# Layer 2 attention of a four-layer model: values read in array quarters, rope rows of two heads side by side, and the projection of a tile placed behind the scores of the next

### Which function is being tuned?

```python
def _L2_xattn_ref(q, kv, seg_id, W_kvc, W_dq, W_uq, W_qr, W_uk, W_kr, W_uv, W_o):
    H, HD = (16, 128)
    KVC, QC, R = (64, 96, 64)
    ...
    kv_c = kv @ W_kvc
    q_c = q @ W_dq
    q_nope = (q_c @ W_uq).reshape(b, lq, H, HD).transpose(0, 2, 1, 3)
    q_rope = (q_c @ W_qr).reshape(b, lq, H, R).transpose(0, 2, 1, 3)
    k_nope = (kv_c @ W_uk).reshape(b, lk, H, HD)
    v = (kv_c @ W_uv).reshape(b, lk, H, HD)
    k_rope = kv_c @ W_kr
    q_rope = _rope(q_rope, lq)
    k_rope = _rope(k_rope, lk)
    scores = (jnp.einsum('bhqd,bkhd->bhqk', q_nope, k_nope) + jnp.einsum('bhqr,bkr->bhqk', q_rope, k_rope)) * scale
    scores = jnp.where(good[:, None, :, :], scores, NEG)
    attn = jax.nn.softmax(scores, axis=-1)
    out = jnp.einsum('bhqk,bkhd->bqhd', attn, v).reshape(b, lq, H * HD)
    return out @ W_o
```

### What does the change do?

Queries: weights are reordered so that matmuls 0 to 7 give the latent rows of two heads on 128 partitions, and matmuls 8 to 15 the rope rows of two heads. Each rope operation of VectorE and GpSimd covers 128 partitions (64 for the crossed halves) where it covered 64 (32), and there are half as many. The sign of the sine moves from the table into an operation. Scores: one matmul of full contraction per head and sequence becomes two parts that accumulate: the latent part in quarters of the array (32 matmuls, 64 rows by 64 columns of weights, 64 columns moving), in two passes with the row halves exchanged, and a rope part for head pairs (16 matmuls, 128 by 64, 128 moving) against a key tile with zero blocks. ScalarE makes both key tiles in place of GpSimd. Reading: four matmuls through the block-diagonal weight (128 by 128, 256 moving) become 16 in array quarters (64 by 64, 128 moving). Order on TensorE: after reading tile t come the scores of t + 1, then the projection of t, the queries of t + 2 and the transposes of t + 3. VectorE's order follows: the rope and the softmax of t + 1, then the residual addition of t.

```diff
+    put("cos", np.concatenate([cos] * 4))
+    put("sin", np.concatenate([sin] * 4))
     i = np.arange(P)
     put("before", (i[:, None] < i[None, :]).astype(np.float32))
...
-            act.mul(c.wq[:, :, KVC:P], wqr, scale)
+            act.mul(c.wq[:, H2 // 2:H2, :].rearrange("p h n -> p (h n)"), wqr.rearrange("p h n -> p (h n)"), scale)
             act.wait_ge(s["l_pre"], 1)
             for n in range(2):
-                act.mul(c.wq[:, 8 * n:8 * n + 8, 0:KVC],
-                        c.bank[6 + n][0:QC, :].rearrange("p (h n) -> p h n", h=8), scale)
+                act.mul(c.wq[:, 4 * n:4 * n + 4, :].rearrange("p h n -> p (h n)"), c.bank[6 + n][0:QC, :], scale)
...
-        q = sb("q_l", [P, LANES, H2, P]); rot = sb("rot_l", [P, LANES, H2, P])
-        key = sb("key_l", [P, LANES, P]); kv2 = sb("kv2", [P, LANES, 2, P])
+        q = sb("q_l", [P, LANES, HP, P]); qa = sb("qa_l", [P, LANES, HP, P]); rot = sb("rot_l", [P, LANES, HP, P])
+        key = sb("key_l", [P, LANES, P]); key_r = sb("key_r_l", [P, LANES, 2, 2, S]); kv2 = sb("kv2", [P, LANES, 2, P])
...
+        def side(n):
+            return slice(64 * n, 64 * n + 64)
+
+        def place(h):
+
+
+            return 4 * (h % 2) + 2 * (h // 2 % 2) + h % 8 // 4
...
             def rope_add(t, j):
-                pool.wait_ge(s["key_ready"], ready(t))
                 pool.wait_ge(s["prob_ready"], halves(t - 1, 1))
-                for m in range(4):
-                    pool.wait_ge(s["rope_done"], quarters(t, m))
-                    nc.gpsimd.tensor_tensor(q[64:P, j, four(m), :], q[64:P, j, four(m), :], rot[64:P, j, four(m), :],
+                for m in range(2):
+                    pool.wait_ge(s["rope_done"], halves(t, m))
+                    nc.gpsimd.tensor_tensor(q[:, j, four(m), :], q[:, j, four(m), :], rot[:, j, four(m), :],
                                             ALU.add).then_inc(s["rope_added"], 1)
 
...
             def queries(t, j):
                 pe.wait_ge(s["qc_copied"], ready(t))
-                pe.wait_ge(s["x_done"], freed(t))
                 for h in range(H2):
+                    if h == HP:
+                        last.then_inc(s["qa_ready"], 1)
+                        pe.wait_ge(s["x_done"], freed(t))
                     last = nc.tensor.matmul(bank(j, h // 4)[:, (h % 4) * P:(h % 4 + 1) * P], wq[:, h, :],
                                             qcT[:, j, :], start=True, stop=True)
                 last.then_inc(s["q_ready"], 1)
@@ -1959,57 +1954,89 @@
                 pe.wait_ge(s["kv_ready"], ready(t))
                 for n in range(2):
                     pe.wait_ge(s["turned_copied"], halves(t, n))
+                    settle(pe, s["read_passed"])
                     for b in range(2):
-                        last = nc.tensor.matmul(bank(j, n)[:, b * D:(b + 1) * D], kv2[:, j, b, :],
-                                                scT[:, j, four(n), 64 * b:64 * b + 64], start=True, stop=True)
-                    last.then_inc(s["read_ready"], 1)
+                        for col in range(2):
+                            for row in range(2):
+                                m = 4 * n + 2 * col
+                                out = bank(j, row)[side(col), n * D:(n + 1) * D].rearrange("p (i k q) -> p i k q", i=2, k=2)
+                                last = nc.tensor.matmul(out[:, :, b, :], kv2[side(row), j, b, side(col)],
+                                                        scT[side(row), j, m:m + 2, side(b)], start=True, stop=True)
+                                if (n, b, col) == (1, 1, 1):
+                                    last.then_inc(s["read_ready"], 1)
 
             def project(t, j):
-                for n in range(2):
-                    pe.wait_ge(s["read_copied"], halves(t, n))
-                    for hp in range(4 * n, 4 * n + 4):
+                for row in range(2):
+                    pe.wait_ge(s["read_copied"], halves(t, row))
+                    for hp in (2 * row, 2 * row + 1, 4 + 2 * row, 5 + 2 * row):
                         last = nc.tensor.matmul(bank(j, 2)[:, 0:D], rd[:, j, hp, :], wvo[:, hp, :],
                                                 start=(hp == 0), stop=(hp == HP - 1))
                 last.then_inc(s["out_ready"], 1)
 
-            def scores(t, j):
-                pe.wait_ge(s["nope_copied"], ready(t))
-                pe.wait_ge(s["key_ready"], ready(t))
-                for h in range(H2):
-                    if h % 4 == 0:
-                        pe.wait_ge(s["rope_added"], quarters(t, h // 4))
-                    for b in range(2):
-                        r = slice(64 * b, 64 * b + 64)
-                        last = nc.tensor.matmul(bank(j, h // 8)[r, (h % 8) * S:(h % 8 + 1) * S],
-                                                q[:, j, h, r], key[:, j, r], start=True, stop=True)
-                    if h % 8 == 7:
-                        last.then_inc(s["scores_ready"], 1)
-
-            def step(t, j, left=3):
-
-                if left > 1:
-                    queries(t + 1, 1 - j)
-                if left > 2:
-                    features(t + 2, j)
+            def latent_scores(t, j, swap):
+
+                if swap == 0:
+                    pe.wait_ge(s["nope_copied"], ready(t))
+                    pe.wait_ge(s["key_ready"], ready(t))
+                else:
+                    pe.wait_ge(s["abs_done"], 4 * ready(t))
+                settle(pe, s["abs_passed"])
+                for n in range(4):
+                    for row in range(2):
+                        m = row ^ swap
+                        hp = 4 * m + n
+                        at = place(2 * hp + row) * S
+                        for b in range(2):
+                            last = nc.tensor.matmul(bank(j, m)[side(b), at:at + S], qa[side(row), j, hp, side(b)],
+                                                    key[side(row), j, side(b)], start=(swap == 0 and n == 0), stop=False,
+                                                    skip_group_check=True)
+                            if (swap, n) == (0, 3):
+                                last.then_inc(s["abs_done"], 1)
+
+            def rope_scores(t, j):
+                for m in range(2):
+                    pe.wait_ge(s["rope_added"], halves(t, m))
+                    for n in range(4):
+                        hp = 4 * m + n
+                        for b in range(2):
+                            pair = bank(j, m)[side(b), :].rearrange("p (c k n) -> p k c n", c=2, k=4)[:, place(2 * hp), :, :]
+                            last = nc.tensor.matmul(pair, q[:, j, hp, side(b)], key_r[:, j, b, :, :],
+                                                    start=False, stop=True, skip_group_check=True)
+                    last.then_inc(s["scores_ready"], 1)
+
+            def step(t, j, left=4):
+
                 turn(t, j, 0)
                 if left > 2:
                     compress(t + 2, j)
                     pe.wait_ge(s["qc_copied"], ready(t + 2))
                 turn(t, j, 1)
                 read(t, j)
+                if left > 1:
+                    latent_scores(t + 1, 1 - j, 0)
+                    latent_scores(t + 1, 1 - j, 1)
+                    rope_scores(t + 1, 1 - j)
                 project(t, j)
-                if left > 1:
-                    scores(t + 1, 1 - j)
+                if left > 2:
+                    queries(t + 2, j)
+                if left > 3:
+                    features(t + 3, 1 - j)
 
             for t in range(2):
                 features(t, t)
             for t in range(2):
                 compress(t, t)
             queries(0, 0)
-            scores(0, 0)
-            with pe.Fori(0, NT // 2 - 1) as i:
+            latent_scores(0, 0, 0)
+            latent_scores(0, 0, 1)
+            rope_scores(0, 0)
+            queries(1, 1)
+            features(2, 0)
+            with pe.Fori(0, NT // 2 - 2) as i:
                 step(2 * i, 0)
                 step(2 * i + 1, 1)
+            step(NT - 4, 0)
+            step(NT - 3, 1, 3)
             step(NT - 2, 0, 2)
             step(NT - 1, 1, 1)
...
 
@@ -2049,18 +2076,32 @@
 
             def read(t, j):
                 act.wait_ge(s["out_ready"], freed(t))
+                act.wait_ge(s["read_ready"], halves(t, 1))
+                for row in range(2):
+                    pairs = rd[:, j, :, :].rearrange("p (n r i) q -> p r n (i q)", n=2, r=2)
+                    act.copy(pairs[:, row, :, :],
+                             bank(j, row)[:, :].rearrange("p (n k) -> p n k", n=2)).then_inc(s["read_copied"], 1)
+
+            def key_copy(t, j):
+                if t >= NT:
+                    return
+                act.wait_ge(s["scores_ready"], halves(t - LANES, 1))
+                tile_keys = c.keysT[:, t * P:t * P + P]
                 for n in range(2):
-                    act.wait_ge(s["read_ready"], halves(t, n))
-                    act.copy(rd[:, j, four(n), :].rearrange("p h (b q) -> p b h q", b=2),
```

(93 more changed lines are left out.)

### What does the profiler show before the change?

One profiled execution on the slowest core, in us unless ns is written; L12 is line 12 of the kernel. 1 busy time (PEld: TensorE's weight loads), 2 busy tenths in 40 slices (PEclk: granted clock), 3 DMA queues, 4 the chain that ended last, 5 costly groups with the idle time before them and its releaser, 6 DMA issues. The chain is left out here.

```text
span 2148.5 us, 42586 instructions
## 1 busy us (share of the span) xinstructions
PE 1773.9 (83%) x14235; PEld 1327.5 (62%) x14238; DVE 1510.6 (70%) x3427; ACT 980.3 (46%) x2343; POOL 956.9 (45%) x1091
## 2 busy tenths in 40 slices
PE   6989845399797599889898789889888986989993
PEld 5869712188575577777777568644444442557772
DVE  7875841276757789899898756689888983554446
ACT  3743131034323355455454334358787875523330
POOL 3420016543338366666666485314344433743330
PEclk9989955599899799999999899879999997999996
DMA  7831026530205000000000201037777753333337
GB/s 230 277 105 60 11 76 179 142 124 6 72 1 162 1 1 0 0 0 0 0 0 0 59 2 45 17 66 156 142 156 147 158 113 106 110 104 107 105 106 249
DMA packets 150747, 182.39 MB, mean 85 GB/s; under 512 B 40193, under 2 KB 132593, under 8 KB 146481
## 3 DMA queue, kind: packets, MB, share of 16 engines
q1 hardware_dynamic: 140769, 158.05, 28.4%
q0 software_dynamic: 9808, 22.23, 3.4%
HBM read 121.78 MB, written 56.79 MB: 83 GB/s over the span
## 5 line engine op out<-in xcount | busy, mean ns | idle before, releaser
L2874 DVE TENSOR_REDUCE mx<-banks 128x4 f32<-128x1024 f32 x256 | 309.5, 1221 | 47.9 <-PE banks L2746 44.1
L2846 ACT ACTIVATE e<-banks 128x512 f32<-128x512 f32 x512 | 280.5, 599 | 90.4 <-PE banks L2768 84.7
L1914 POOL TENSOR_TENSOR q_l<-q_l,rot_l 64x512 f32<-64x512 f32 x128 | 162.4, 1269 | 129.3 <-DVE rot_l L2112 129.3
L2783 PE MATMUL banks<-e,val 128*32 128x256 f32 x2048 | 169.5, 404 | 9.9 <-ACT nd L2841 8.3
L2768 PEld LDWEIGHTS banks<-q,k 64*128 64x128 f32 x1024 | 79.5, 192 | 127.3 <-ACT e L2846 99.6
L2768 PE MATMUL banks<-q,k 64*128 64x256 f32 x1024 | 133.2, 339 | 22.8 <-ACT e L2846 22.1
L2746 PE MATMUL banks<-k,q 62*128 62x256 f32 x1024 | 113.4, 302 | 19.8 <-DVE mx L2874 7.7
L1946 PE MATMUL banks<-qcT,wq_abs 96*128 96x128 f32 x1024 | 125.8, 282 | 0.0
L3061 POOL DMA_INDIRECT y<-y,y_row x71 | 69.0, 971 | 125.3 <-DVE y L3336 120.4
L1946 PEld LDWEIGHTS banks<-qcT,wq_abs 96*128 96x128 f32 x1024 | 120.0, 196 | 2.5
L1971 PE MATMUL banks<-wvo,rd_l 128*128 128x256 f32 x512 | 115.9, 379 | 0.0
(11 more groups left out here) (445 smaller groups left out, 4732.4 us busy)
## 6 DMA issues: line engine op xcount, KB each, us to landing
k<-k_parts SPq DMA_DIRECT2D x128, 128.0 KB, 5.3
q<-q_parts SPq DMA_DIRECT2D x64, 256.0 KB, 4.2
got<-rows SPq DMA_DIRECT2D x71, 129.0 KB, 2.2
k_parts<-k_parts_a SPq DMA_DIRECT2D x64, 128.0 KB, 3.3
moe_rows<-zero_a SPq DMA_DIRECT2D x16, 512.0 KB
w<-in_e0w SPq DMA_DIRECT2D x16, 512.0 KB
q_parts<-parts SPq DMA_DIRECT2D x64, 128.0 KB, 2.7
rec<-rec_rows SPq DMA_DIRECT2D x64, 128.0 KB, 2.5
```

What stands on the lines that cost most here:

```text
L1914: nc.gpsimd.tensor_tensor(q[64:P, j, four(m), :], q[64:P, j, four(m), :], rot[64:P, j, four(m), :], ALU.add).then_inc(s["rope_added"], 1)
L2783: last = nc.tensor.matmul(readout[32 * g:32 * g + 32, side], val[:, a.n % 2, g, i, lt, :], e[:, slot(i, r), lt, :], start=(i == 0 and lt = ...
L2846: nc.scalar.activation(e[:, slot(i, r), :, :].rearrange("p k n -> p (k n)"), scoresT(i, r)[:, :], ACT.Exp).then_inc(s["exp_ready"], 1)
L2874: v.tensor_reduce(mx[:, a.n, :, 0, at:at + 2], c.banks[:, 2 * p:2 * p + 2, :].rearrange("p g (a n) -> p g a n", a=2), AX.X, ALU.max, negat ...
```

### How long did it take before?

| what | value |
|---|---|
| time, median of 3 (lowest to highest) | 2151.97 us (2151.4 to 2153.76) |
| the profiled execution: its time, its span | 2150.64 us, 2148.5 us |
| mean granted TensorE clock, share of full | 0.909 |
| TensorE matmuls busy | 1773.9 us, 83% |
| VectorE busy | 1510.6 us, 70% |
| ScalarE busy | 980.3 us, 46% |
| GpSimd busy | 956.9 us, 45% |
| from 740 to 1190 us, inside layer 2's attention: TensorE, VectorE, ScalarE, GpSimd busy | 403.8, 403.5, 228.0, 287.2 us of 450 |

### What was expected?

TensorE was taken to bound each tile; -1.07 us rope wait, -0.45 us turn and reading, +1.2 us scores gave -0.3 us a tile, about -9 us, plus perhaps 3 us at the ends against key copies: 2142 us, 8 in 10 within 2116 to 2168.

### Did it help?

Faster: a run takes 0.85% less time than it did.

| | before | after |
|---|---|---|
| median of 11 runs (lowest to highest) | 2150.91 us (2141.84 to 2155.64) | 2131.52 us (2124.65 to 2140.25) |
| ratio after to before, 95% interval | | 0.9915 (0.9895 to 0.9934) |
| span of the profiled execution | 2148.5 us | 2128.0 us |
| stage of layer 2's attention | 499.0 us | 480.3 us |
| distance between tiles, mean of tiles 10 to 20 | 14.88 us | 14.50 us |

The account below looks back on a forecast made before the run.

Parts of the forecast that it names:

- the price of the stage's ends: At the stage's ends, shorter first rope chain and projection over last softmax: perhaps 3 us gained, against six small key copies.
- The sum for one tile: In the changed stage, wait removed, cheaper turn and reading, dearer scores: -0.3 us a tile, about -9 us in 31 tiles.
- The prices of quartered scores: Scores after: 64 latent records at 22 ns, 32 rope records at 60 ns, drains 0.2 us; 3.5 us, +1.2 us.
- The old price, 36 ns: Scores before: 64 matmul records of two column halves at 36 ns each, 2.3 us a tile.
- four abreast: Latent scores: if quarter matmuls truly run four at a time, the kernel ends near 2125 us; no separate chance given.
- TensorE bounds it: One tile of the changed stage: TensorE sets its 14.83 us, idle only 1.07 us for rope addition and 0.43 us.
- Projection and queries only change places: TensorE's order: both, about 3.6 us each, merely swap places and lie over the softmax; no gain or cost counted.

### Why was the prediction right in direction and too small in size?

Forecast were 2142 us from 2152, a gain of 10 us or 0.46%. Measured was 2131.52 us, 0.85% by the ratio and 19.4 us between the medians. The main cause of the outcome: before, a tile's distance of 14.88 us was set by chains around TensorE, above all VectorE's and GpSimd's rope, for which the last scores waited 1.07 us. After the change no such wait is left between 900 and 1020 us, and TensorE's own work with 0.8 us of short stops, 14.5 us, is the distance. That gives 0.38 us for each of 29 distances, 10.9 us. The stage's ends give another 7.8 us.

- **The step that failed was the price of the stage's ends.** The forecast counted all 31 distances at -0.3 us, which is 9 us, and for the ends 3 us less ScalarE's key copies; to come to 2142, that leaves only about 1 us net. Beyond 10.9 us from the 29 inner distances the runs showed 7.8 us at the ends:
  - The start gave 2.9 us. The first rope is 4.3 us shorter (8.52 to 4.22 us). Against that, the first queries start 0.6 us later, for the key copies that ScalarE makes first and GpSimd's zeroing that it still waits for, and the path from queries through rope to maximum loses another 0.7 us. So the forecast had the right mechanism here. With the wait for the zeroing moved in the kernel before, the start was 2.53 us shorter as well, but the changed kernel doesn't use this way. The old rope with the old place of the wait gave starts of 19.60, 18.55 and 18.48 us in three kernels, and the halved rope gave 16.66, 16.68 and 16.40, so that the start's gain is 1.8 to 3.2 us.
  - Tile 0 to 1 gave 1.9 us. The stretch no longer holds a projection (3.6 us), against dearer scores.
  - Tile 30 to 31 gave 2.0 us. No transposes and no compression for a later tile are left in it. In the kernel before TensorE had less to do there too, but waited instead, 0.93 us for the softmax and 1.25 us for the rope, and took its usual 14.83 us. After the change its own work is the bound, and the missing work shortened the tile from 14.50 to 12.79.
  - Behind the last tile it was 0.9 us. There the kernel before waits 3.7 us for the softmax and TensorE's clock falls to 1.2 GHz: its last reading takes 3.14 us instead of 2.02. After the change a projection lies in that wait and the clock stays at 2.4 GHz.
- **The sum for one tile was nearly right.** It was: 1.07 us of rope wait away, 0.45 us less for turn and reading, 1.2 us more for scores, together -0.3 us. Measured were 2.35 to 1.93 us for turn and reading (-0.42), and 3.27 us with the wait to 3.43 us for the scores (+0.16, forecast +0.13), together -0.26. Every second tile of the kernel before waited longer for the rope (1.16 us instead of 1.04) and took 14.92 us instead of 14.83, so the mean gain is 0.38.
- **The prices of quartered scores came out, by estimates without a shown source.** They were 22 ns a record for the latent part, 60 ns for the rope part and 0.2 us for drains; no line of the kernel before shows any of them. 64 latent records took 1.53 us (961.08 to 962.61), 24 ns each with the 0.23 us wait between the passes; 32 rope records took 1.90 us, 59 ns each. The old price, 36 ns, was too high: in one piece the 64 old records take 2.02 us, 32 ns each. The two errors were small. In the favourable case, "four abreast" and 2125 us, the condition came true and the time didn't: four latent records do start in every 58 ns, but each pass of 32 records is so short that running out and the wait between the passes take 0.6 of the 1.53 us.
- **"TensorE bounds it" was too simple.** TensorE was 90% busy, but two chains of other engines set the pace. With a third of the rope operations of VectorE left out of the kernel before (the exchange of the rope's halves, so that its result is not the program's), the distance fell to 14.28 us and not by the whole wait, and a wait of 0.66 us for the softmax appeared ahead of the first turn. The forecast had no second chain; it was not harmed by this, since the new order lays 7.3 us of projection and queries over the softmax. That was luck as far as the forecast is concerned.
- **"Projection and queries only change places" hid what makes the parts work.** Of the versions that compute the whole program, none with a part alone or a part put back kept the gain. The change with full-array reading took 2148.5 us (ratio 0.9994 to the kernel before), so the 0.56 us a tile of the quartered reading is as large as the whole gain. The change in the old order took 2199.3 us: 0.91 us a tile of wait for the softmax and 0.99 us for the copies between reading and projection. The new order alone took 2244.2 us in one run, since twelve rope operations don't fit behind the queries. The quartered reading alone took 2153.4 us (ratio 1.0009).
- **The price of the change is in the scores.** The old scores, unhindered, took 2.02 us; now they take 3.43. The halved rope pays for itself only because the old scores stood 1.07 us waiting and the reading became cheaper. The kernel before with a third of its rope operations left out, in the old order and with the old scores, took 2123.0 us, 8.5 less than the changed kernel: so much would a shorter rope be worth that doesn't make the scores dearer.

On array quarters, the Trainium skill, "TensorE: Matmul & The Clock Gate", section "Packing small matmuls", says that small matmuls at different row and column places run concurrently, with about 4 ns between their starts. The trace agrees that they run side by side: of its single records with 64x64 weights and 64 moving columns four start in every 58 ns; with weights in column halves (128x64, also 64 columns) two do. In the reading, the four records of a group start 6 to 7 ns apart, not 4.

Still open: the start and the ends were read from single profiled executions. Tile 0 to 1 depends on when the clock rises: with ScalarE's wait moved in the kernel before, the start was 2.53 us shorter and tile 0 to 1 1.50 us longer, as its queries took 7.12 us instead of 5.63. The halved rope and the quartered latent scores come from one layout of the queries and were never run apart.

### What carries over to other kernels?

When an engine is 90% busy with one visible wait, ask which chain comes second before pricing the removal: here removing 1.07 us of wait gave 0.6 us. A cheaper operation is worth its time only in an order where its result isn't needed at once: quartered reading, whose output can be copied only when it is complete, gained 0.56 us a tile with the scores behind it and nothing with the projection behind it. And lay out the first and last tiles of a pipelined loop by themselves; here they made two fifths of the stage's gain. A wait that is gone from one place may have moved: follow the path to the next result before booking it.

### What did the runs show of the hardware?

- Turning from the full array to smaller tiles shows a gap ahead of the weight loads. Lines of the kernel after (full array to quarters, then quarters to quarters), and of the full-reading version (full array to quarters):

```profile
959.73 0.42 PEld L1963 LDWEIGHTS banks<-scT_l,kv 64*64 64x64 f32 x16 [0.17 <-issue]
...
960.98 0.64 PEld L1990 LDWEIGHTS banks<-key_l,qa_l 64*64 64x64 f32 x32
```

```profile
964.73 0.56 PEld L1985 LDWEIGHTS banks<-key_l,qa_l 64*64 64x64 f32 x32 [0.33 <-issue]
```

  From full array to quarters the gap is 0.17 to 0.33 us; there is none between reading and latent scores, both in quarters, and none from turn to full-array reading. But from quarters to the column halves of the rope scores it is only 0.07 us, and from column halves back to the full array 0.07 us before and 0.17 us after, so that not every change has the same price. The Trainium skill, "TensorEngine Tiling (Array Packing)", section "Tiling Modes", says that changing the mode drains the engine and that changing the tile alone doesn't; these gaps agree where the full array is left, and no cost beyond 0.07 us shows from quarters to column halves.
- In a stream of float32 records that loads new weights for each, a group takes the same time whatever the number of tiles in it: 58 ns with 64 moving columns (four quarters, or two column halves), 109 ns with 128 (four quarters in the reading, two column halves in the rope scores). A full-array record with 256 moving columns takes 216 ns.
- The two passes of latent scores are held apart by a wait of TensorE for its own matmuls, which leaves it idle for 0.23 us a tile.
- The clock at a loop's ends is worth microseconds: queries took 7.12 us, nearly all at 1.2 GHz, where they took 5.63 with the clock risen 3.8 us into them and 3.84 in the middle of the stage. The last reading took 3.14 us at 1.2 GHz, behind a wait of 3.7 us, and 2.02 us at full clock.
- VectorE's rope product takes 0.69 us on 32, 64 or 128 partitions with 512 elements each, and GpSimd's addition 1.27 us on 64 or 128; at these shapes only the number of operations counts.
